# A pipelined mixture-and-scan stretch: output products in four parts over four halves, the first mixture's chain two halves earlier

**Profile.** One profiled execution on the slowest core, in us unless ns is written; L12 is line 12 of the kernel. 1 busy time (PEld: TensorE's weight loads), 2 busy tenths in 40 slices (PEclk: granted clock), 3 DMA queues, 4 the chain that ended last, 5 costly groups with the idle time before them and its releaser, 6 DMA issues. The chain is left out here.

```text
span 4770.8 us, 67380 instructions
## 1 busy us (share of the span) xinstructions
PE 3934.5 (82%) x21236; PEld 2722.7 (57%) x21236; DVE 3169.0 (66%) x5066; ACT 2565.3 (54%) x3413; POOL 2128.3 (45%) x1344
## 2 busy tenths in 40 slices
PE   3899999968788888888888888888888866569998
PEld 2776667534455554555555555545555544458887
DVE  4444444422788889888898888898887889711111
ACT  1677677613556556565566565565665644223222
POOL 1000000000455564654655645646546457468886
PEclk7999999978888888988888888899888866689999
DMA  2355556761211221221221112212211111068886
GB/s 87 99 154 169 161 169 178 221 191 45 65 56 56 65 62 54 65 67 50 61 65 58 56 52 69 63 54 65 66 50 58 41 45 42 29 176 223 217 226 165
DMA packets 320473, 464.32 MB, mean 97 GB/s; under 512 B 32521, under 2 KB 200714, under 8 KB 309754
## 3 DMA queue, kind: packets, MB, share of 16 engines
q1 hardware_dynamic: 278458, 340.21, 24.1%
q0 software_dynamic: 41664, 119.73, 9.4%
HBM read 364.39 MB, written 106.73 MB: 99 GB/s over the span
## 5 line engine op out<-in xcount | busy, mean ns | idle before, releaser
L1101 POOL TENSOR_TENSOR m_dBx<-dtx,m_B 128x1024 f32<-128x1024 f32 x512 | 1206.3, 2360 | 1225.4 <-DVE m_h L1363 1224.8
L1576 ACT ACTIVATE bank<-m_dt,A 128x512 f32<-128x512 f32 x1024 | 695.8, 689 | 1018.3 <-DVE m_h L1363 1016.3
L1363 DVE TENSOR_TENSOR_SCAN m_h<-bank,m_dBx 128x512 f32<-128x512 f32 x1024 | 1193.4, 1208 | 63.5 <-ACT bank L1576 40.8
L1811 PE MATMUL bank<-ident,m_h 128*128 128x128 f32 x4096 | 679.9, 317 | 267.3 <-DVE m_acc L1376 248.0
L1811 PEld LDWEIGHTS bank<-ident,m_h 128*128 128x128 f32 x4096 | 551.7, 163 | 510.6 <-DVE m_h L1363 177.3
L1376 DVE SCALAR_TENSOR_TENSOR m_acc<-bank,m_CT,m_acc 128x512 f32<-128x512 f32 x960 | 668.6, 739 | 225.1 <-PE bank L1811 223.0
L1705 PE MATMUL bank<-f_xT,gu_w 128*128 128x512 f32 x1280 | 640.5, 648 | 3.7 <-issue 2.0
L1705 PEld LDWEIGHTS bank<-f_xT,gu_w 128*128 128x128 f32 x1280 | 261.0, 215 | 281.0 <-issue 267.6
L595 PE MATMUL t_bank<-t_T,t_V 128*16 128x128 f32 (+3 forms) x6144 | 396.5, 279 | 0.0
L1055 POOL MEMSET half<- 128x4 f32 x1 | 0.1, 101 | 836.0 <-issue 836.0
L595 PEld LDWEIGHTS t_bank<-t_T,t_V 128*16 128x16 f32 (+3 forms) x6144 | 313.1, 118 | 82.9 <-issue 78.2
(11 more groups left out here) (221 smaller groups left out, 5948.3 us busy)
## 6 DMA issues: line engine op xcount, KB each, us to landing
m_B<-b_rows SPq DMA_DIRECT2D x256, 256.0 KB, 3.3
t_T<-pad_coefficients SPq DMA_DIRECT2D x192, 304.0 KB, 3.6
gu_w<-in_gu_w SPq DMA_DIRECT2D x160, 256.0 KB, 3.8
convolved<-t_result SPq DMA_DIRECT2D x96, 256.0 KB, 2.4
t_conv<-convolved SPq DMA_DIRECT2D x96, 256.0 KB, 3.8
gated<-t_gated SPq DMA_DIRECT2D x96, 256.0 KB, 3.6
f_h<-gated SPq DMA_DIRECT2D x16, 1536.0 KB, 9.5
out<-f_x SPq DMA_DIRECT2D x32, 512.0 KB, 4.2
```

What stands on the lines that cost most here:

```text
L1101: nc.gpsimd.tensor_tensor(m_dBx[:, part, :], dtx[:, part, :], m_B[:, n % 2, :].unsqueeze(1).to_broadcast([P, HALF, L]), ALU.mult)\
L1363: nc.vector.tensor_tensor_scan(m_h[n % 2][:, j, :], decay_bank[k % RING_A][:, :], m_dBx[:, j, :], 0.0, ALU.mult, ALU.add).then_inc(scanned, 1)
L1576: nc.scalar.activation(decay_bank[k % RING_A][:, :], m_dt[r][:, j, :], ACT.Exp, scale=A[:, j, n:n + 1])\
L1811: last = nc.tensor.transpose(ph.psum("h", n, i)[:, j * P:(j + 1) * P], m_h[n % 2][:, j, i * P:(i + 1) * P], ident[:, :])
```

**Old kernel.**

- median of three runs: 4774.01 us
- profiled execution: its time, its span: 4772.76 us, 4770.8 us
- TensorE busy: 3934.5 us (82%)
- VectorE busy: 3169.0 us (66%)
- ScalarE busy: 2565.3 us (54%)
- GpSimd busy: 2128.3 us (45%)
- one turn of the steady part (2200.87 to 2388.56 us): length: 187.69 us
- in it: VectorE, TensorE, ScalarE, GpSimd busy: 163.25, 158.43, 113.72, 104.47 us
- in it: granted TensorE clock: 0.87 of full speed

**Computes.**

```python
# first block, its end
out = u * out                                    # gated convolution
x = x + out @ o_w + o_b
# second block: first mixture
weights, indices = top_k(softmax(flat @ router_w), 2)
comb = sum(one_hot(indices, 16) * weights, axis=1)
h = silu(flat @ wg) * (flat @ wu) * comb         # 16 routed; 2 shared without comb
x = x + h @ wd
# third block: scan
xc, res = split(x @ W_in); xs = silu(conv(xc))
dt = softplus((xs @ W_x)[:, :64] @ W_dt + b_dt)
def step(h, inp):                                # 512 steps, 512 x 16 states
    h = dA_t * h + dBx_t
    y = einsum('bdn,bn->bd', h, C_t)
x = x + ((ys + xs * D) * silu(res)) @ W_out
# fourth block: second mixture (top 2 of 8 experts); its products run after this stretch
```

**Change tried.** The output products for the sequence to come, two groups of two token tiles in halves 30 and 31, become four groups of one tile in halves 28 to 31; VectorE adds each by itself, all in half 0 of the next turn (before: halves 1 and 2). The chain of the first mixture moves: its statistics from half 3 to 1, ranking from 8 to 7, weighting from 10 to 8, the ten gate-and-up products from halves 7 to 19 to halves 6 to 17, the four down products from 22 to 25 to 20 to 23, the middle norm from 26 and 28 to 24 and 26. The scan's preparation (step sizes, their ScalarE pieces) and the residual products move along by one or two halves; the entering products `xc` go to halves 0, 1 and 3. The number of multiplications is unchanged.

```diff
-                      [("xc", 0), ("xc", 1), ("out", 0), ("out", 1), ("xc", 2),
-                       ("xT", 0), ("xT", 1), ("xc", 3), ("logits", 0)]
+                      [("xc", 0), ("xc", 1), ("xc", 2), ("xc", 3), ("xT", 0), ("xT", 1), ("out", 0), ("out", 1),
+                       ("logits", 0)]
...
-                       ("CT",), ("comb", 3), ("ranks",), ("g", 8), ("up", 8), ("comb", 4), ("dt", 0), ("comb", 5),
-                       ("g", 9), ("up", 9), ("dt", 1), ("comb", 6), ("comb", 7), ("dt", 2), ("dt", 3)]
+                       ("CT",), ("comb", 3), ("comb", 4), ("ranks",), ("dt", 0),
+                       ("g", 9), ("up", 9), ("comb", 5), ("dt", 1), ("comb", 6), ("comb", 7), ("dt", 2), ("dt", 3)]
                       + [("down", i) for i in range(NT)]
-                      + [("res", j) for j in range(NB)] + [("mxT", 0), ("mxT", 1), ("o", 0), ("o", 1)], ahead=1)
+                      + [("res", j) for j in range(NB)] + [("mxT", 0), ("mxT", 1)]
+                      + [("o", i) for i in range(NT)], ahead=1)
...
# GpSimd
-                    if a and n == 1:
+                    if a and n == 0:
                         rstd(f0, t)
...
# VectorE
                 def first_mixture(at):
+                    if at == 0:
+                        for i in range(NT):
+                            add_o(t, i)
                     if at == 1:
-                        add_o(t, 0)
-                    if at == 2:
-                        add_o(t, 1)
-                    if at == 3:
                         enter_statistics(t)
+                    if at == 7:
+                        rank(r0, t, 0, s0)
+                    for j in {7: (0,), 8: (1,), 9: (2,), 10: (3,), 11: (4,), 12: (5,), 13: (6,), 14: (7,), 16: (8,),
+                              18: (9,)}.get(at, ()):
+                        hide(t, j, d)
                     if at == 8:
-                        rank(r0, t, 0, s0)
-                    for j in {8: (0,), 9: (1,), 10: (2,), 11: (3,), 12: (4,), 13: (5,), 14: (6,), 16: (7,), 18: (8,),
-                              20: (9,)}.get(at, ()):
-                        hide(t, j, d)
-                    if at == 10:
                         weigh(r0, t, s0)
...
-                    for j in {14: (0,), 15: (1,), 16: (2,), 17: (3,), 18: (4,), 19: (5,), 21: (6, 7)}.get(at, ()):
+                    for j in {14: (0,), 15: (1,), 16: (2,), 17: (3, 4), 18: (5,), 19: (6, 7)}.get(at, ()):
                         weigh_hidden(t, j)
-                    for i in {23: (0,), 24: (1,), 25: (2,), 26: (3,)}.get(at, ()):
+                    for i in {21: (0,), 22: (1,), 23: (2,), 24: (3,)}.get(at, ()):
                         add_down(t, i)
...
# ScalarE
-                    if at == 9:
+                    if at == 8:
                         exp_gap(r0, t)
...
                             copy_T(m_xT[r], t, "mxT", k)
...
-                    for j in {18: (0,), 19: (1,), 20: (2,), 22: (3,)}.get(at, ()):
+                    for j in {16: (0,), 17: (1,), 18: (2,), 19: (3,)}.get(at, ()):
...
                         softplus_in(t - 1, 1 - r, j, a)
...
# TensorE
-            def outputs(t, k):
+            def outputs(t, i):
...
-                pe.wait_ge(pt.free("o", k), pt.before(t, "o", k))
-                for i in (2 * k, 2 * k + 1):
-                    out = pt.psum("o", k)[:, i % 2 * E:(i % 2 + 1) * E]
-                    for g in range(NCG):
-                        nc.tensor.matmul(out, f0_h[:, g, i * P:(i + 1) * P], o_w[:, g, :], start=(g == 0), stop=False)
-                    last = nc.tensor.matmul(out, one_row[:, :], o_b[:, :], start=False, stop=True)
-                last.then_inc(pt.ready, 1)
+                pe.wait_ge(pt.free("o", i), pt.before(t, "o", i))
+                out = pt.psum("o", i)[:, 0:E]
+                for g in range(NCG):
+                    nc.tensor.matmul(out, f0_h[:, g, i * P:(i + 1) * P], o_w[:, g, :], start=(g == 0), stop=False)
+                nc.tensor.matmul(out, one_row[:, :], o_b[:, :], start=False, stop=True).then_inc(pt.ready, 1)
...
+                    if at in (0, 1):
+                        run(b, ("xc", at), enter, t, 1 - r, at)
                     if at == 3:
-                        run(b, ("xc", 0), enter, t, 1 - r, 0)
-                        run(b, ("xc", 1), enter, t, 1 - r, 1)
+                        run(b, ("xc", 2), enter, t, 1 - r, 2)
+                        run(b, ("xc", 3), enter, t, 1 - r, 3)
                     if at == 4:
+                        for k in range(KE):
+                            run(a, ("xT", k), transpose_x, f0, t, t, "xT", k)
                         run(d, ("out", 0), leave, t, 1 - r, 0)
...
                     if at == 18:
-                        run(b, ("dt", 0), step_size, t, 0)
-                        combs(5)
-                    if at == 19:
-                        gate_ups(9)
-                        run(b, ("dt", 1), step_size, t, 1)
-                    if at == 20:
                         combs(6, 7)
                         run(b, ("dt", 2), step_size, t, 2)
-                    if at == 22:
+                    if at == 19:
                         run(b, ("dt", 3), step_size, t, 3)
-                        run(a, ("down", 0), down, t, 0)
-                    if 23 <= at < 26:
-                        run(a, ("down", at - 22), down, t, at - 22)
-                    if 26 <= at < 30:
-                        run(s, ("res", at - 26), residual, t, r, at - 26)
-                    if at == 30:
+                    if 20 <= at < 24:
+                        run(a, ("down", at - 20), down, t, at - 20)
+                    for j in {24: (0, 1), 25: (2,), 26: (3,)}.get(at, ()):
+                        run(s, ("res", j), residual, t, r, j)
+                    if at == 28:
                         for k in range(KE):
                             run(a, ("mxT", k), transpose_x, m, t, t, "mxT", k)
-                        run(a and more(t), ("o", 0), outputs, t, 0)
-                    if at == 31:
-                        run(a and more(t), ("o", 1), outputs, t, 1)
+                    if 28 <= at < 32:
+                        run(a and more(t), ("o", at - 28), outputs, t, at - 28)
```

More of the change, by code:

```diff
@@ L822, in mixtures_and_scan @@
         pt = Products(sem, "pt", bank[0:4],
-                      [("xc", 0), ("xc", 1), ("out", 0), ("out", 1), ("xc", 2),
-                       ("xT", 0), ("xT", 1), ("xc", 3), ("logits", 0)]
[L825 to L828, removed]
-                         ("CT",), ("comb", 3), ("ranks",), ("g", 8), ("up", 8), ("comb", 4), ("dt", 0), ("comb", 5),
-                         ("g", 9), ("up", 9), ("dt", 1), ("comb", 6), ("comb", 7), ("dt", 2), ("dt", 3)]
+                      [("xc", 0), ("xc", 1), ("xc", 2), ("xc", 3), ("xT", 0), ("xT", 1), ("out", 0), ("out", 1),
+                       ("logits", 0)]
+                      + [(w, j) for j in range(4) for w in ("g", "up")]
+                      + [("g", 4), ("up", 4), ("fT", 0), ("g", 5), ("up", 5), ("combT",),
+                         ("g", 6), ("up", 6), ("fT", 1), ("g", 7), ("up", 7), ("comb", 0),
+                         ("low",), ("comb", 1), ("logits", 1), ("g", 8), ("up", 8), ("comb", 2),
+                         ("CT",), ("comb", 3), ("comb", 4), ("ranks",), ("dt", 0),
+                         ("g", 9), ("up", 9), ("comb", 5), ("dt", 1), ("comb", 6), ("comb", 7), ("dt", 2), ("dt", 3)]
                       + [("down", i) for i in range(NT)]
-                      + [("res", j) for j in range(NB)] + [("mxT", 0), ("mxT", 1), ("o", 0), ("o", 1)], ahead=1)
-        early = [("o", 0), ("o", 1)]
+                      + [("res", j) for j in range(NB)] + [("mxT", 0), ("mxT", 1)]
+                      + [("o", i) for i in range(NT)], ahead=1)
+        early = [("o", i) for i in range(NT)]
         def states(n):
@@ L1021, in turn @@
                     if a:
-                        for j in {4: (3,), 5: (4, 5), 6: (6, 7), 7: (8, 9), 8: (10,), 9: (11,), 10: (12,)}.get(n, ()):
+                        for j in {3: (3,), 4: (4, 5), 5: (6, 7), 6: (8, 9), 7: (10,), 8: (11,), 9: (12,)}.get(n, ()):
                             next_gate_up(t, j)
@@ L1025, in turn @@
                         store_b(t - 1, 1 - r)
-                    if a and n == 13 and more(t):
+                    if a and n == 12 and more(t):
                         sp.wait_ge(pt.ready, pt.done(t, "down", NT - 1))
                         load_gated(t + 1)
-                    if a and n == 14:
+                    if a and n == 13:
                         store_x2(t)
@@ L1140, in turn @@
                         scatter(t - 3, n - 9)
-                    if b and n in (10, 12):
-                        softplus_low(t - 1, (n - 10) // 2)
-                    if a and n == 13:
+                    if b and n in (9, 11):
+                        softplus_low(t - 1, (n - 9) // 2)
+                    if a and n == 12:
                         rstd(m, t)
```

(108 more changed lines are left out.)

**Forecast.** VectorE was taken to set the pace, busy 163.25 of 187.69 us per steady turn, so only its waits could move. Terms summed to -1.9 us per turn, about -30 us over 16 turns: 4743 us, range 4700 to 4792.

**After the run.** The kernel now needs 1.4% more time.

The changed kernel takes 4845.35 us (four runs, 4841.19 to 4846.41) against 4774.74 us, a ratio of 1.0143 (95% interval 1.0127 to 1.0159): slower by 71 us, where 31 us faster was forecast. The profiled span is 4842.7 us. VectorE's busy time hardly moved (3171.5 us against 3169.0); what grew is its waiting.

A forecast was written before the change was run, and what follows sets the result against it.

The forecast's parts named there:

- Entering part: Products that leave the scan no longer wait for GpSimd's gating; an estimated 0.8 us per turn saved.
- Weighting of the mixture one half behind its ranking: ScalarE still has convolution entries, a norm and a Silu ahead of the exponential; a new wait of an estimated 2.0 us.
- Output products in four parts: Two waits of 2.85 and 1.83 us become three of 0.9 us with one tile per half; 2.0 us saved.
- Down products without a step-size product ahead: Last step-size product no longer precedes the first down product; its 2.97 us wait falls to 1.0, 2.0 us saved.
- Last hidden tile: Less VectorE work stands before it, so its 1.75 us wait grows to about 2.4; 0.6 us lost.
- Four small additions for two larger ones: VectorE's added work from the split output products, an estimated 0.3 us per turn.
- The strongest way to the other side: ScalarE's chain about 2 us later each for weighting and last hidden tile: +2 us per turn, 4806 us; slower given 0.27.

**Why the prediction was wrong.**

It forecast 31 us faster, from waits on TensorE that were to shrink, and the kernel became 71 us slower (4845.35 against 4774.74 us).

**Main cause: the reads that free the PSUM banks of the entering products stand too late in ScalarE's queue.** The new order puts the four products that enter the scan (`xc`) one after another into the ring of four PSUM banks, so that the transposes and the product that leaves the scan, which stand behind them, need those banks read first. ScalarE reads `xc` 2 and 3 in half 5 of a turn's 32, behind decays that wait for VectorE's scans of half 5, while the leaving product stands in half 4 of TensorE's queue, ahead of the states that VectorE needs in half 5. TensorE, which was to run ahead of VectorE, was thus tied to it: in one turn it stood idle 1.98 and 1.40 us, its granted clock was 0.50 in the same stretch, the leaving product took 5.78 instead of 3.72 us, and VectorE waited 7.64 us (7.26 in the next turn, 7.0 to 8.5 in all 14 with both products). With those reads put one half earlier, and nothing else, the changed kernel took 4788.64 us; with all four reads in half 3, and GpSimd's gating, for which the first two wait, ahead of them, 4752.99 us, 92 us less than as it was changed and faster than the kernel before (0.996, interval 0.9945 to 0.9974). The earlier gating alone took off 8 us, and 15 us in the kernel before, so it is the place of the reads that counts.

Point by point:

- *Entering part, -0.8 us per turn expected, as the leaving product would no longer wait for GpSimd's gating.* This is the step that failed. The forecast put a saving here and no price on the new places in the list of products. It did not follow the ring of banks: which product had the same bank four places before, which engine reads it, and what stands ahead of that read. The wait in half 5 cost 3.9 us more per turn than the two waits it replaced (7.45 against 3.5). The saving itself does not show either: with the gating earlier in the kernel before and nothing else, one wait of 1.79 us went, a later one grew by 1.7, and the steady turns stayed at 187.6 to 187.8 us.
- *Weighting of the mixture one half behind its ranking, +2.0 us expected.* Right in mechanism and size: VectorE waited 2.44 and 2.15 us for the exponential, which stands behind the convolution's entries, a norm and Silus. With the weighting a half later the kernel took 4823.73 us, 22 us less; 0.6 to 0.9 us of the wait moved to the next hidden tile.
- *Output products in four parts, -2.0 us expected.* Right, and larger: the waits from half 28 to half 2 fell by 3.1 us per turn, though the first entering product, now right behind them, brought a wait of 2.24 us of its own in half 1 of one of the two turns.
- *Down products without a step-size product ahead, -2.0 us expected.* The wait behind the first of them fell from 2.97 to 1.34 us, 1.6 saved. What was left out is what the denser halves ahead of it cost: two new waits of 1.22 and 2.20 us for states; halves 13 to 25 together wait 1.8 us more.
- *Last hidden tile, +0.6 us expected, with less VectorE work ahead of it.* It cost 1.0 us: a wait of 1.75 became 2.76.
- *Four small additions for two larger ones, +0.3 us expected.* Not seen: VectorE was busy 163.2 us per turn, mean of two turns, against 163.25.
- *The strongest way to the other side* was named as ScalarE running 2 us later each for the weighting and the last hidden tile, with 4806 us. ScalarE was the engine, but its reads of PSUM were what cost; its exponential and its Silu came within 0.4 us of what was counted for them.

With both moves (reads and gating earlier, weighting in half 9) the kernel took 4728.31 us, 44 us less than before: the new order's own gain at the output products is real, and was buried. Not all of the 44 us are the order's: the kernel before took 4759.2 us with the earlier gating alone, so 31 us lie between the two orders. That this is the gain forecast is chance, as its terms came out otherwise. Earlier reads in the kernel before were not tried. What the denser halves 13 to 25 lose, 1.8 us per turn, was read from the trace and not tried; nor were the 11 us that the filling turns lost.

The Trainium skill, "Perfetto Trace Analysis", section "Identifying Performance Opportunities", says that a gap which repeats through a stretch on the engine that should be saturated can mean that SBUF or PSUM has run out of room for the next tile. This trace agrees: the gap of 7.0 to 8.5 us came in all 14 turns, and behind it was a ring of four banks that were all still unread; what helped here was an earlier read, with no more room.

**What to carry to other kernels.**

Where products share a ring of buffers, a new order of products is a new set of waits: for each piece, find the one that had its buffer before, the engine that reads it, and what stands ahead of that read in that engine's queue. If that chain leads back to the engine which the piece is to run ahead of, the lead is gone, however well the busy times of the halves balance. Where TensorE's wait names such a read as its releaser (here `<-ACT m_xc`), moving the read, which was one line here, is worth a try before the order is given up. And a wait that one piece no longer has is not yet time saved: here, in the kernel before, it came back two halves later.

**What the runs showed of the hardware.**

Waits on TensorE went along with a lower clock, and that cost time of its own. In the changed kernel the engine stood idle 1.98 us ahead of the transposes, its granted clock went from 1.00 to 0.50, the 1.2 GHz level, at about 2389 us, and it stood idle another 1.40 us; the 16 instructions of the leaving product then took 5.78 us, which at 1.00 took 3.64 in the run with all reads in half 3 and the gating earlier. By these two times an estimated 2.1 of the 7.64 us were the clock's. The Trainium skill, "TensorE: Matmul & The Clock Gate", part 1 (the clock gate), has a table of two states of the clock, 1.2 and 2.4 GHz; the stretches inside this wait agree, with 0.50 from 2390 to 2395 us and 1.00 from 2397 us on.

The idle time right ahead of a product did not decide its clock. In the kernel before, the same leaving product came after 2.34 us of idleness, ran at 1.00 and took 3.72 us. With the gating earlier that idleness was gone, and the clock was then 0.50 under a product a few microseconds later, which took 5.38 us instead of 3.68 in the steady turns. The wait taken from TensorE was paid back there by a slower product, and the turn kept its length.
